# Attention over edges: the turn back of the scan moves ahead of the fifth message group and the third group of target-score products

## The chip, the cores and the metric

The kernel runs on one core of a Trainium2 chip. The metric is the device time of one execution in microseconds (us). Several executions were timed and one more was recorded by the hardware profiler; every duration below comes from that recorded one.

The engines are named as the profile names them: PE is TensorE (its weight loads stand apart as PEld), DVE is VectorE, ACT is ScalarE, POOL is GpSimd, SP is SyncE, which here only starts DMAs. Each engine works through its own instruction stream in order and waits on semaphores for the others.

## The reference

The program is a graph network of two layers with 3125 nodes and 100000 edges, sorted by target. The change concerns one piece of the second layer: attention over edges, with 8 heads of 32 numbers and 8 edge types.

```python
def _L1_gnn_ref(x, W, attn_src, attn_dst, edge_index, edge_type):
    h_all = jnp.einsum('nf,rof->rno', x, W).reshape(r, n, h, d)
    h_src = h_all[edge_type, src]
    h_dst = h_all[edge_type, dst]
    scores = jnp.einsum('ehd,hd->eh', h_src, attn_src) + jnp.einsum('ehd,hd->eh', h_dst, attn_dst)
    scores = jnp.where(scores > 0, scores, NEG_SLOPE * scores)
    amax = jnp.maximum(jax.ops.segment_max(scores, dst, num_segments=n), 0.0)
    w = jnp.exp(scores - amax[dst])
    denom = jax.ops.segment_sum(w, dst, num_segments=n) + 1e-12
    w = w / denom[dst]
    msg = h_src * w[..., None]
    out = jax.ops.segment_sum(msg, dst, num_segments=n)
```

For each edge a score per head is made from its source's and its target's row, its maximum over the edges of a target is subtracted, and the source's row, weighted by the exponential, is added up by target. Everything around it (two graph convolutions, two mixing layers, two expert layers) is the same before and after.

## The kernel before

`attend` does this piece. The edges stand in 784 chunks of 128, one edge to a partition. They are worked off in 28 **parts** of 28 chunks (`NPART`, `PART`); since the edges are sorted, the targets of a part fit into 128 lanes. The loop over parts is a pipeline written out by hand on each engine: in iteration p, from -1 to 27, TensorE adds up the messages of part p, VectorE and TensorE make the maxima of part p + 1 (called n on VectorE), and TensorE makes the target scores of part p + 2.

What each part takes, by the names in the code:

- **The gather** (`RowGather.fetch`, L2470): GpSimd issues an indirect DMA for each chunk, which brings the rows of its 128 source nodes (256 numbers and 8 source scores) into one of three ring buffers (`RING`). The ring's memory is shared with earlier stages, hence the names `relations_or_ring`, `tables_or_ring` and `xn_or_ring`. Before the first chunk of a group of four it waits on `used` until the messages of three parts earlier have read that slot.
- **Target scores** (`own_scores`): with the one-hots of a chunk's targets (`ohT`, made by VectorE at L2708) TensorE picks the targets' scores, one product of 128x64 per chunk (L2610), in 7 groups of four (`MG`, `MGRP`). After the seventh group VectorE picks the edge's type out of them (L2712 to L2726) and adds the gathered source scores (`scores`, L2736, which waits until the part's rows have landed, and L2739).
- **Maxima by a scan**: TensorE turns the scores so that edges run along the free axis (`flip`, L2618). VectorE scans forward and backward (L2751, L2759). Between the scans the ends of the runs go through TensorE as a row (`to_row`, L2625), VectorE (`between_runs`, L2765 to L2770) and TensorE as a column (`to_column`, L2629). Then TensorE turns the result back (`flip_back`, L2634, the **turn back**) and VectorE subtracts the maxima from the scores (`below_greatest`, L2782 to L2785).
- **Weights**: ScalarE takes the exponentials (`shares`, L2577, L2579); VectorE multiplies the gathered rows by them (`weigh`, L2801, seven instructions).
- **Messages** (`messages`, L2647): for each chunk a product of a one-hot of its targets' lanes (`oh`, 128x128) with the weighted rows (128x264), added up in `acc` over the part, again in seven groups of four. After the last product of a group TensorE adds one to `used`. `add_carry` (L2652) adds what a target carries over from the part before; ScalarE copies the total, `take_last` (L2657) takes the last target's sum out of it, and SP stores it.
- **The one-hots** `oh` have one buffer. VectorE makes group q of the next part (`onehots(n, q)`, L2810) over group q of the part that TensorE is adding up, so it waits until that group has been read:

```python
v.wait_ge(used, (p - 1) * MG + q + 1)
```

VectorE's stream in an iteration, from the second scan on: `scan_again`, `onehots(n, 3)`, `below_greatest(n)`, `onehots(n, 4)`, `weigh(n)`, `own_scores(n + 1)`, `scores(n + 1)`. Groups 5 and 6 of the one-hots follow in the next iteration.

TensorE's stream alternates steps of the scan with groups of products that can run while VectorE works on the scan. Before the change the end of an iteration reads: `to_column(p + 1, 1)`, own group 2 of part p + 2, message group 4 of part p, turn back of part p + 1, own groups 3 to 6, message groups 5 and 6, carry, `take_last`. Groups are counted from 0, so own group 2 is the third and message group 4 the fifth.

Of the kernel before, what the change touches and what calls it, by code (L numbers as in the profile page):

```python
# [2474 lines left out]
def attend(g, name, c, near_rows, targets, sums, gaps, gather, ahead, oh, masked):  # L2475
# [8 lines left out]
    with ExitStack() as ctx:  # L2484
# [40 lines left out]
        def slots(p):  # L2525
            return gather.slots[p % RING]
# [4 lines left out]
        with nc.Block() as block:  # L2531
            @block.gpsimd
            def _(pl):
                for n in range(ahead, NC):
                    p, j = n // PART, n % PART
                    if j % MGRP == 0 and p >= RING:
                        pl.wait_ge(used, (p - RING) * MG + j // MGRP + 1)
                    gather.fetch(n)
# [57 lines left out]
            @block.tensor  # L2596
            def _(pe):
                def own_scores(p, *groups):
                    if p >= NPART:
                        return  # L2600
                    for q in groups:
                        if q == 0:
                            pe.wait_ge(near_in[p % 2], 16 * (p // 2 + 1))
                            pe.wait_ge(ohT_ready, 2 * p + 1)
                            if p:
                                pe.wait_ge(own_ready, p)
                        if q == half // MGRP:
                            pe.wait_ge(ohT_ready, 2 * p + 2)
                        for j in range(q * MGRP, (q + 1) * MGRP):
                            mm = nc.tensor.matmul(po[:, j // bank, j % bank * sc:(j % bank + 1) * sc],  # L2610
                                                  ohT[:, j * P:(j + 1) * P], near[:, p % 2, :], start=True, stop=True)
                        if q == MG - 1:
                            mm.then_inc(own_sum, 1)

                def flip(p):
                    pe.wait_ge(st_ready, p + 1)
                    for k in range(2):
                        mm = nc.tensor.transpose(pseq[0:PH, k * P:(k + 1) * P],  # L2618
                                                 st[:, p % 2, k, :, :].rearrange("p h r -> p (h r)"), c.ident)
                    mm.then_inc(turned, 1)  # L2620

                def to_row(p, k):
                    pe.wait_ge(ends, 2 * p + k + 1)
                    end = (2 * P - 1, 0)[k]
                    nc.tensor.transpose(prow, s[:, end:end + 1], c.ident[0:PH, 0:PH]).then_inc(row_out, 1)  # L2625

                def to_column(p, k):
                    pe.wait_ge(into_in, 2 * p + k + 1)
                    nc.tensor.transpose(pcol, into, c.ident[0:1, 0:1]).then_inc(col_out, 1)  # L2629

                def flip_back(p):
                    pe.wait_ge(scanned, p + 1)
                    for k in range(2):
                        mm = nc.tensor.transpose(pback[:, k * PH:(k + 1) * PH], s[:, k * P:(k + 1) * P],  # L2634
                                                 c.ident[0:PH, 0:PH])
                    mm.then_inc(back, 1)

                def messages(p, q):
                    n = p * MG + q
                    if q == 0:  # L2640
                        pe.wait_ge(share_ready, p + 1)
                        if p:
                            pe.wait_ge(total_ready, p)
                    pe.wait_ge(oh_ready, n + 1)
                    pe.wait_ge(msg_ready, n + 1)
                    for j in range(q * MGRP, (q + 1) * MGRP):
                        mm = nc.tensor.matmul(acc[:, 0:RW], oh[:, j, :], slots(p)[:, j, :], start=j == 0, stop=False)  # L2647
                    mm.then_inc(used, 1)

                def add_carry(p):  # L2650
                    pe.wait_ge(carry_ready, p + 1)
                    nc.tensor.matmul(acc[:, 0:RW], c.ident[0:1, 0:P], carry, start=False, stop=True).then_inc(summed, 1)  # L2652

                def take_last(p):
                    pe.wait_ge(total_ready, p + 1)
                    pe.wait_ge(msg_ready, MG * min(p + 2, NPART))
                    nc.tensor.matmul(pcar[0:1, 0:RW], c.part_last[:, p:p + 1], total, start=True, stop=True  # L2657
                                     ).then_inc(carried, 1)

                def nothing(*_):  # L2660
                    pass
                gaps.turn_flag(pe, pseq)
                own_scores(0, *range(MG))
                for p in range(-1, NPART):
                    more = p + 1 < NPART
                    of_this = messages if p >= 0 else nothing
                    if more:
                        flip(p + 1)
                    own_scores(p + 2, 0)
                    of_this(p, 0)  # L2670
                    if more:
                        to_row(p + 1, 0)
                    of_this(p, 1)
                    if more:
                        to_column(p + 1, 0)
                    own_scores(p + 2, 1)
                    of_this(p, 2)
                    if more:
                        to_row(p + 1, 1)
                    of_this(p, 3)  # L2680
                    if more:
                        to_column(p + 1, 1)
                    own_scores(p + 2, 2)
                    of_this(p, 4)
                    if more:
                        flip_back(p + 1)
                    own_scores(p + 2, 3, 4, 5, 6)
                    of_this(p, 5)
                    of_this(p, 6)
                    if p >= 0:  # L2690
                        add_carry(p)
                        take_last(p)
# [874 lines left out]
```

## Time and profile before

| | us |
|---|---|
| median of 3 runs | 3812.36 (3807.86 to 3814.38) |
| the profiled execution, whole | 3810.18 |
| its span, first to last instruction | 3808.5 |
| stage of attention over edges, first own product to last `take_last` | about 2433 to 3445 |
| TensorE, VectorE, GpSimd busy over the span | 2993.7, 2063.0, 1170.9 |

A row of the timeline gives the start and the length of one instruction, or of a run of like ones merged (x tells how many records), and in brackets how long the engine had stood idle before it and what released it. A float32 matmul is two records. Matmuls overlap, so a merged row of TensorE can end after the next one starts. A row of a stretch gives the busy time of PE, PEld, DVE, ACT and POOL in that order, and PEclk, the granted TensorE clock: 1.00 is 2.4 GHz and 0.50 is 1.2 GHz.

### The profile page before, as it was taken

The page shows a single profiled execution, that of the slowest core. Times are in us where ns is not written, and L with a number is a line of the kernel's source. Part 1 is how long each engine was busy: PE and PEld are TensorE (multiplying, and loading weights), DVE is VectorE, ACT ScalarE, POOL GpSimd, SP SyncE. Part 2 cuts the span into 40 slices and gives each one's busy share as a digit, 9 for nine tenths or more (in the row PEclk, how much of TensorE's full clock was granted, in tenths as well). Part 3 has the DMA queues.
Part 4 walks back from the last instruction along what each step waited for, and adds up shares of the span by engine and source line. Part 5 has one row for each costly group of instructions (what it writes and reads, how often), then busy time and mean ns, then how long its engine had stood idle before and what let it go on. Part 6 is the DMA issues. An engine that isn't in the chain of part 4 may idle for free. (4 is left out here: it accounts for less than half of the span.)

```text
span 3808.5 us, 47338 instructions
## 1 busy us (share of the span) xinstructions
PE 2993.7 (79%) x13799; PEld 2298.6 (60%) x13800; DVE 2063.0 (54%) x5095; ACT 773.5 (20%) x1562; POOL 1170.9 (31%) x1204
## 2 busy tenths in 40 slices
PE   2899979997998965599996799577767666666797
PEld 1576758885886753388885354466546455453484
DVE  6999943332333456000003675588877777774345
ACT  0122212221222233133221232100000000003232
POOL 3820000000000001500003100777777777750505
PEclk8999989998999975699997899688878787776899
DMA  2722244544442001411222523444444444433224
GB/s 77 284 116 95 97 121 127 129 112 116 137 121 69 0 1 45 142 61 55 77 77 66 112 118 114 131 137 138 138 129 136 138 129 137 129 90 98 75 85 111
DMA packets 321691, 406.51 MB, mean 107 GB/s; under 512 B 42535, under 2 KB 261520, under 8 KB 318128
## 3 DMA queue, kind: packets, MB, share of 16 engines
q1 hardware_dynamic: 249536, 227.87, 19.0%
q0 software_dynamic: 55792, 159.24, 14.9%
q10 hardware_dynamic: 16256, 18.10, 1.5%
q8 instruction: 51, 0.84, 0.1%
q14 instruction: 56, 0.46, 0.0%
HBM read 282.57 MB, written 122.54 MB: 106 GB/s over the span
## 5 line engine op out<-in xcount | busy, mean ns | idle before, releaser
L496 PE MATMUL counts_acc<-onehot_lo,onehot_key 128*128 128x400 bf16 x2000 | 364.5, 338 | 44.8 <-DVE onehot_key L478 44.7
L2470 POOL DMA_INDIRECT relations_or_ring<-relation_rows,table_row x280 | 280.7, 1003 | 343.3 <-SPq L2244 258.3
L475 DVE TENSOR_SCALAR onehot_lo<-node_ids,source_lo 128x800 bf16<-128x800 int16 x1000 | 356.7, 427 | 0.0
L496 PEld LDWEIGHTS counts_acc<-onehot_lo,onehot_key 128*128 128x128 bf16 x2000 | 268.2, 139 | 145.2 <-DVE onehot_key L478 84.5
L607 PE MATMUL agg_agg<-xn_or_ring,agg_slab 128*128 128x257 f32 x1250 | 277.3, 381 | 26.2 <-DMA agg_slab<-edge_counts 26.2
L607 PE MATMUL agg_agg<-x_gnn,agg_slab 128*128 128x257 f32 x1250 | 278.4, 382 | 19.0 <-DMA agg_slab<-edge_counts 19.0
L1238 DVE TENSOR_SCALAR ffn_xe<-ffn_pt,xn_or_ring 128x256 f32<-128x256 f32 x60 | 29.9, 539 | 456.5 <-PE ffn_pt L1199 456.5
L2470 POOL DMA_INDIRECT xn_or_ring<-relation_rows,table_row x252 | 253.1, 1005 | 76.8 <-issue 75.3
L2470 POOL DMA_INDIRECT tables_or_ring<-relation_rows,table_row x252 | 251.1, 996 | 80.8 <-issue 75.9
L607 PEld LDWEIGHTS agg_agg<-xn_or_ring,agg_slab 128*128 128x128 f32 x1250 | 237.6, 190 | 61.8 <-DMA agg_slab<-edge_counts 26.3
L607 PEld LDWEIGHTS agg_agg<-x_gnn,agg_slab 128*128 128x128 f32 x1250 | 238.4, 191 | 55.4 <-DMA agg_slab<-edge_counts 19.7
L2610 PE MATMUL att_po<-att_near,att_onehotT 128*128 128x64 f32 x1568 | 229.0, 306 | 27.8 <-issue 21.8
L2610 PEld LDWEIGHTS att_po<-att_near,att_onehotT 128*128 128x128 f32 x1568 | 215.9, 220 | 39.3 <-issue 38.5
L1213 PE MATMUL ffn_ph<-ffn_xe,wide_w 128*128 128x256 f32 x960 | 220.1, 388 | 9.0 <-ACT ffn_h L1255 7.6
L731 POOL TENSOR_TENSOR x_residual<-x_residual,agg_z 128x256 f32 (+1 forms) x25 | 18.1, 726 | 660.6 <-issue 384.9
L1222 PE MATMUL ffn_py<-wide_w,ffn_h 128*128 128x256 f32 x960 | 216.2, 384 | 5.1 <-ACT ffn_h L1255 5.1
L641 DVE TENSOR_SCALAR agg_inv<-agg_agg 128x1 f32<-128x1 f32 x50 | 7.9, 158 | 378.1 <-PE agg_agg L607 378.1
L1213 PEld LDWEIGHTS ffn_ph<-ffn_xe,wide_w 128*128 128x128 f32 x960 | 186.2, 195 | 38.2 <-ACT ffn_h L1255 10.0
L1222 PEld LDWEIGHTS ffn_py<-wide_w,ffn_h 128*128 128x128 f32 x960 | 181.2, 191 | 34.7 <-issue 10.9
L1094 POOL DMA_INDIRECT coll_got<-expert_rows_out,slots x50 | 49.0, 980 | 471.6 <-SPq L1071 456.7
L2618 PE MATMUL att_pseq<-ident,att_scores 128*112 128x128 f32 x56 | 18.9, 440 | 220.0 <-DVE att_scores L2739 220.0
L2106 PE MATMUL tab_po<-relations_or_ring,tables_or_ring 128*128 128x512 f32 (+1 forms) x500 | 186.9, 529 | 0.0
(507 smaller groups left out, 5266.5 us busy)
## 6 DMA issues: line engine op xcount, KB each, us to landing
agg_slab<-edge_counts SPq DMA_DIRECT2D x50, 1600.0 KB, 8.0
edge_counts<-counts_out SPq DMA_DIRECT2D x100, 400.0 KB, 2.3
relation_rows<-tables_or_ring SPq DMA_DIRECT2D x25, 1056.0 KB, 3.9
att_targets<-targets SPq DMA_DIRECT2D x28, 896.0 KB, 5.2
wide_w<-L_ffn_W ACTq DMA_DIRECT2D x14, 1024.0 KB, 7.1
expert_rows_in<-blank_rows POOLq DMA_DIRECT2D x34, 256.0 KB
expert_rows_out<-blank_rows POOLq DMA_DIRECT2D x33, 256.0 KB
ffn_xin<-expert_rows_in SPq DMA_DIRECT2D x31, 256.0 KB
```

Of the source, the lines that this page charges most:

```text
L475: nc.vector.tensor_scalar(oh_lo[:, k, j, :], c.nodes[:, 0:LO], lo[:, ds(at + j, 1)], None, ALU.is_equal)
L496: mm = nc.tensor.matmul(acc[:, k, h, 0:HALF_LO], oh_key[:, k, :, j], oh_lo[:, k, j, h * HALF_LO:(h + 1) * HALF_LO], start=False, stop=Fals ...
L607: mm = nc.tensor.matmul(pa[:, b, 0:D + 1], slab[:, b, k * P:(k + 1) * P], xn[:, k, 0:D + 1], start=(k == 0), stop=(k == NT - 1))
L731: nc.gpsimd.tensor_tensor(tile_of(add_to, t), tile_of(add_to, t), z[:, b, :], ALU.add).then_inc(added, 1)
L1094: nc.gpsimd.indirect_dma_start(got[:, t % depth, k, :], None, rows_out, bass.IndirectOffsetOnAxis(ap=slots[:, k, t:t + 1], axis=0)).then_i ...
L1213: mm = nc.tensor.matmul(ph[:, m % 4, 0:UNIT], w1s[:, b, k, m * P:(m + 1) * P], xe[:, k, :], start=(k == 0), stop=(k == KT - 1))
L1222: mm = nc.tensor.matmul(py[:, s, 0:D], h[:, m, s * P:(s + 1) * P], w2s[:, b, m, :], start=(m == 0), stop=(m == mt - 1))
L1238: ins = nc.vector.tensor_scalar(xe[:, k, :], pt[:, k * UNIT:(k + 1) * UNIT], ln[0][:, k, ds(e, 1)], ln[1][:, k, ds(e, 1)], ALU.mult, ALU.add)
L2106: mm = nc.tensor.matmul(po[:, at % depth, 0:w], stT[:, t % 2, k, :], wt[:, k, n * MMN:n * MMN + w], start=(k == 0), stop=(k == KT - 1))
L2470: self.nc.gpsimd.indirect_dma_start(self.slots[p % RING][:, j, :], None, self.rows_of, bass.IndirectOffsetOnAxis(ap=self.c.row[:, n:n + 1] ...
L2610: mm = nc.tensor.matmul(po[:, j // bank, j % bank * sc:(j % bank + 1) * sc], ohT[:, j * P:(j + 1) * P], near[:, p % 2, :], start=True, sto ...
L2618: mm = nc.tensor.transpose(pseq[0:PH, k * P:(k + 1) * P], st[:, p % 2, k, :, :].rearrange("p h r -> p (h r)"), c.ident)
```

## The change

Two calls move behind the turn back: own group 2 joins groups 3 to 6, and message group 4 comes after them.

```diff
--- before.py
+++ after.py
@@ -2680,11 +2680,10 @@
                     of_this(p, 3)
                     if more:
                         to_column(p + 1, 1)
-                    own_scores(p + 2, 2)
-                    of_this(p, 4)
                     if more:
                         flip_back(p + 1)
-                    own_scores(p + 2, 3, 4, 5, 6)
+                    own_scores(p + 2, 2, 3, 4, 5, 6)
+                    of_this(p, 4)
                     of_this(p, 5)
                     of_this(p, 6)
                     if p >= 0:
```

The instruction streams show it. TensorE's in iteration 0, before, from message group 2 on (L2610 are own products, L2647 messages, L2634 the turn back; x4 is one group):

```order
L2647 MATMUL att_acc<-relations_or_ring,mixing_or_onehot 128x264 x4
L2625 MATMUL att_pseq<-ident,att_scan 1x112
L2647 MATMUL att_acc<-relations_or_ring,mixing_or_onehot 128x264 x4
L2629 MATMUL att_pseq<-ident,att_into 112x1
L2610 MATMUL att_po<-att_near,att_onehotT 128x64 x4
L2647 MATMUL att_acc<-relations_or_ring,mixing_or_onehot 128x264 x4
L2634 MATMUL att_pseq<-ident,att_scan 128x112 x2
L2610 MATMUL att_po<-att_near,att_onehotT 128x64 x16
L2647 MATMUL att_acc<-relations_or_ring,mixing_or_onehot 128x264 x8
L2652 MATMUL att_acc<-att_carry,ident 128x264
```

The same stretch of TensorE's stream after the change:

```order
L2647 MATMUL att_acc<-relations_or_ring,mixing_or_onehot 128x264 x4
L2625 MATMUL att_pseq<-ident,att_scan 1x112
L2647 MATMUL att_acc<-relations_or_ring,mixing_or_onehot 128x264 x4
L2629 MATMUL att_pseq<-ident,att_into 112x1
L2634 MATMUL att_pseq<-ident,att_scan 128x112 x2
L2610 MATMUL att_po<-att_near,att_onehotT 128x64 x20
L2647 MATMUL att_acc<-relations_or_ring,mixing_or_onehot 128x264 x12
L2652 MATMUL att_acc<-att_carry,ident 128x264
```

The turn back stands right behind `to_column`, then come 20 own products in one piece, then 12 messages in one piece, the first four of which are message group 4.

VectorE's stream in iteration 0, before, from the second scan to the next part's scores:

```order
L2759 SCALAR_TENSOR_TENSOR att_scan<-run_far,att_first,att_scan 112x256
L2810 TENSOR_TENSOR mixing_or_onehot<-node_ids,att_prel 128x512
L2782 TENSOR_SCALAR att_greatest<-att_pseq 128x224
L2783 SCALAR_TENSOR_TENSOR att_old<-att_old,first_gap,att_greatest 1x8
L2785 TENSOR_TENSOR att_less<-att_scores,att_greatest 128x224
L2810 TENSOR_TENSOR mixing_or_onehot<-node_ids,att_prel 128x512
L2801 TENSOR_TENSOR tables_or_ring<-tables_or_ring,att_pshare 128x4x256 x7
L2712 TENSOR_TENSOR att_of_type<-type_f,relations 128x224
```

After the change it is the same stream (each line number is one less). The second L2810 is `onehots(n, 4)`; its wait is for message group 4, which on TensorE now stands behind the 20 own products. GpSimd's, ScalarE's and SP's streams are the same too.

## Rows read from the trace of the kernel before

**Rows 1.** Who waited, VectorE, 2433 to 3415 us: total us, times, longest.
```profile
DVE att_row L2765 <- PE att_pseq L2625: 73.0, 54, 2.5
DVE att_greatest L2782 <- PE att_pseq L2634: 36.7, 27, 1.4
```

**Rows 2.** Line 2470, GpSimd's gather, whole run: who waited for it (us, times).
```profile
  DVE att_scores L2736: 67.5, 19
```

**Rows 3.** VectorE's timeline: start us, us, engine, line, names, [idle before <-releaser].
```profile
2477.71 0.54 DVE L2736 TENSOR_TENSOR att_scores<-tables_or_ring,att_own 128x224 f32<-128x224 f32 x1
...
2708.29 0.54 DVE L2736 TENSOR_TENSOR att_scores<-xn_or_ring,att_own 128x224 f32<-128x224 f32 x1
...
2742.34 0.54 DVE L2736 TENSOR_TENSOR att_scores<-relations_or_ring,att_own 128x224 f32<-128x224 f32 x1 [0.92 <-DMA relations_or_ring<-relation_rows,table_row]
...
3403.01 0.54 DVE L2736 TENSOR_TENSOR att_scores<-relations_or_ring,att_own 128x224 f32<-128x224 f32 x1 [5.46 <-DMA relations_or_ring<-relation_rows,table_row]
```

**Rows 4.** GpSimd's timeline, same columns, two of its row gathers.
```profile
2485.47 0.95 POOL L2470 DMA_INDIRECT relations_or_ring<-relation_rows,table_row  x1 [0.30 <-PE att_acc L2647]
...
3398.81 0.95 POOL L2470 DMA_INDIRECT relations_or_ring<-relation_rows,table_row  x1 [0.30 <-issue]
```

**Rows 5.** VectorE's timeline, same columns, from 2683 to 2728 us.
```profile
2683.54 0.26 DVE L2765 COPY att_row<-att_pseq 1x112 f32<-1x112 f32 x1 [1.56 <-PE att_pseq L2625]
...
2708.86 0.39 DVE L2739 SCALAR_TENSOR_TENSOR att_scores<-att_scores 128x224 f32<-128x224 f32 x1
...
2716.65 0.26 DVE L2765 COPY att_row<-att_pseq 1x112 f32<-1x112 f32 x1 [2.47 <-PE att_pseq L2625]
...
2723.67 0.75 DVE L2759 TENSOR_TENSOR_SCAN att_scan<-run_far,att_first,att_scan 112x256 f32<-112x256 bf16 x1
...
2726.54 0.39 DVE L2782 TENSOR_SCALAR att_greatest<-att_pseq 128x224 f32<-128x224 f32 x1 [1.40 <-PE att_pseq L2634]
...
2727.53 0.68 DVE L2810 TENSOR_TENSOR mixing_or_onehot<-node_ids,att_prel 128x512 f32<-128x512 int16 x1
2728.24 8.00 DVE L2801 TENSOR_TENSOR xn_or_ring<-xn_or_ring,att_pshare 128x1024 f32<-128x1024 f32 x7
```

**Rows 6.** TensorE's timeline, same columns, 2709 to 2734 us.
```profile
2709.31 0.67 PE L2618 MATMUL att_pseq<-ident,att_scores 128*112 128x128 f32 x2 [5.05 <-DVE att_scores L2739]
...
2712.53 3.83 PE L2647 MATMUL att_acc<-tables_or_ring,mixing_or_onehot 128*128 128x264 f32 x8
...
2723.22 0.21 PE L2629 MATMUL att_pseq<-ident,att_into 1*112 1x1 f32 x1
2723.37 1.10 PE L2610 MATMUL att_po<-att_near,att_onehotT 128*128 128x64 f32 x8
2724.31 2.00 PE L2647 MATMUL att_acc<-tables_or_ring,mixing_or_onehot 128*128 128x264 f32 x8
2726.14 0.36 PE L2634 MATMUL att_pseq<-ident,att_scan 112*128 112x112 f32 x2
2726.34 3.70 PE L2610 MATMUL att_po<-att_near,att_onehotT 128*128 128x64 f32 x32
2729.87 3.78 PE L2647 MATMUL att_acc<-tables_or_ring,mixing_or_onehot 128*128 128x264 f32 x16
```

**Rows 7.** Stretches: length, busy us (xinstructions) by engine, PEclk, DMA, GB/s.
```profile
2726.20:2729.90 3.70, 3.70 (x36) 3.70 (x34) 3.26 (x6) 1.16 (x3) 2.78 (x4) 1.00 0.38 105
...
2460.60:2469.40 8.80, 8.80 (x42) 8.72 (x42) 8.31 (x13) 1.16 (x3) 6.67 (x8) 0.50 0.41 109
...
2501.50:2504.90 3.40, 1.45 (x6) 0.66 (x4) 3.40 (x5) 0.38 (x1) 2.48 (x4) 1.00 0.45 136
2504.90:2508.30 3.40, 1.04 (x2) 0.11 (x2) 3.26 (x6) 0.00 (x0) 2.50 (x3) 0.50 0.47 123
```

**Rows 8.** TensorE's timeline, as rows 6, in the stage's first iteration.
```profile
2460.24 0.25 PE L2629 MATMUL att_pseq<-ident,att_into 1*112 1x1 f32 x1 [1.22 <-DVE att_into L2770]
...
2462.55 6.95 PE L2610 MATMUL att_po<-att_near,att_onehotT 128*128 128x64 f32 x32
```

## Prediction

> **What bounds the kernel now.** The change touches one stage alone, the attention over edges (`attend`), so the page's busy shares of whole engines say little. I read that stage, from about 2433 to 3446 us, in three views, and then one part of it instruction by instruction. First, who VectorE waits for [rows 1]: its two named waits for TensorE are `att_row` (73.0 us) and `att_greatest` (36.7 us, 27 times). Second, the gather of the edges' rows, which GpSimd issues [rows 2]: VectorE waited 67.5 us for it, in 19 parts. Third, when `scores` (L2736) starts in each part [rows 3]: part 1 at 2477.71 and part 8 at 2708.29 with no gather wait, part 9 at 2742.34 with the first one, part 27, the last, at 3403.01 after a wait of 5.46. The 26 parts between the first and the last of these took 925.3 us, 67.5 of it gather, so VectorE's own chain needs (925.3 - 67.5) / 26 = 32.99 us a part; the seven parts without a wait agree, (2708.29 - 2477.71) / 7 = 32.94. The gather's pace is (3403.01 - 2742.34) / 18 = 36.70 us. So VectorE starts 29 us behind the gather (2477.71, where the line of landings traced back from 3403.01 has 3403.01 - 26 x 36.70 = 2448.8), catches up at part 9 and then waits about 3.5 us in each part. **The end of the stage is set by the gather, and VectorE has 67.5 us in hand over 26 parts, 2.6 us a part.** That allowance is what the change is paid from.
>
> **Where the gather itself waits.** GpSimd issues row after row from before the stage to 3398.81, and where a slot has to come free (the row at 2485.47, which names L2647) the gap before it is the same 0.30 us as at the last one [rows 4]. It is held by nothing that the change moves, as long as the message groups finish within the ring of three parts. The fifth message group is about 5 us later in the change, but GpSimd reaches its slots 16 rows, some 21 us, after those of the first group, which is not moved. Nothing comes or goes here.
>
> **The change, part by part.** No instruction is added or taken away; in 26 iterations (those that make the scores of parts 2 to 27) TensorE's stream is put in another order. Each float32 matmul stands as two records, so x8 is a group of four. I work it through in the part of 2708.29.
>
> (1) *The turn back comes earlier.* Now TensorE, after `to_column` at 2723.22, runs own group 2 and message group 4, 0.94 + 1.83 us from start to start, and only at 2726.14 the turn back (L2634) [rows 6]. VectorE had ended its second scan at 2723.67 + 0.75 = 2724.42 and stood 1.40 us in front of L2782 [rows 5]. In the change TensorE waits for the scan. A step of TensorE that was waiting starts 0.06 us after the VectorE instruction that frees it (L2739 ends at 2709.25, L2618 starts at 2709.31 [rows 5, 6]), so the turn starts at 2724.48. The 1.40 us in front of L2782 is gone, since the one-hot of group 3, some 0.7 us that follow the scan, covers the turn. Alone that would be a gain of 1.4 us a part, 36 us of VectorE's time.
>
> (2) *VectorE waits one instruction later, and longer.* `onehots(n, 4)` (L2810, at 2727.53 [rows 5]) overwrites the one-hots that message group 4 of the part before reads, and waits on `used` for it. Before, that group was done ahead of the turn; now it stands behind 20 target-score products. From the turn: 2724.48 + 0.20 to the first product (2726.14 to 2726.34 in the rows), 20 products at the pace of the 16 (2726.34 to 2729.87, 3.53 us, so 4.41), and the group's 2.00 us [rows 6]: 2731.09, and 0.04 until VectorE sees it (turn ends 2726.50, L2782 starts 2726.54). `onehots(n, 4)` thus starts at 2731.13 in place of 2727.53, **3.60 us later, with the gain of (1) already in it**. Behind it in VectorE's queue stand `weigh` (L2801), the selection of own scores and `scores` of the next part, so all of them move, and TensorE's `flip` with them.
>
> (3) *What hides it.* The gather wait does, up to 2.6 us a part. 26 x 3.60 = 93.6, less 67.5, is **+26.1 us**: VectorE's chain then needs 36.59 us a part, as long as the gather's 36.70, but it starts 29 us behind and never catches up. The end moves to 2477.71 + 26 x 36.59 = 3429.1. The gather's wait should vanish altogether.
>
> (4) *Message groups 5 and 6, the carry, `take_last`.* They follow group 4 as before. TensorE would end groups 5 and 6 at about 2731.1 + 3.8 = 2734.9 and the carry under 1 us later [rows 6], and `take_last` still waits for the end of `weigh`, at 2728.24 + 8.00 + 3.60 = 2739.8 [rows 5]: covered by 4 us. If that cover went, TensorE would set the part, which (5) comes nowhere near. The stores and loads that SP issues behind the totals are up to 4 us later a part, with a whole part's time in hand. In the last two iterations there are no own products; the turn saves under 1 us there and the group's wait takes it back: nothing.
>
> (5) *TensorE's clock.* TensorE now idles from about 2723.43 to 2724.48, then has 4.6 us with only the turn and own products. Both levels stand in the trace [rows 7]: at 1.00 (2.4 GHz) through 2726.20 to 2729.90, own products that came straight behind messages; 0.50 (1.2 GHz) through 2460.60 to 2469.40, own products only, with gaps of 1.22 us before them [rows 8]; and in 2501.50 to 2504.90 the level was 1.00 with TensorE busy 1.45 of 3.40 us, and 0.50 right behind it. The new stretch lies between these: more idle than the first, less than the last. The Trainium skill (TensorE: Matmul & The Clock Gate, "A second HAM failure mode: psum-queue depth-cycling") says that short idles between groups of matmuls, when they are frequent enough, make the clock swing between its levels. By that rule the stretch loses the clock often, by the 2726 row never; the two sums are the upper bound below and the +26.1.
> The price of a loss: 16 own products took 6.95 us at the low level [rows 8] against 3.70, 0.20 each; a message group 3.83 against 2.00 [rows 6]. All 20 and the group: 4.1 + 1.8 = 5.9 us. The level was still up some microseconds into such a stretch in the third row, so I take half the products (2.0) and two thirds of the group (1.2), 3.2 us, all of it on VectorE's wait. How often: the wait in front of `att_row`, which is TensorE's slow start, is 2.47 in one part and 1.56 in another [rows 5], so the level changes fall at several places of a part. Bounds are none and all 26; I take one part in three, 8.7 x 3.2 = **+27.7 us**.
>
> Sum: 26.1 + 27.7 = +53.8 us on the profiled execution's 3810.2 (its span is 3808.5) gives **3864 us, 1.4% slower**. The median of the runs, 3812.4, lies 2.2 us above that execution, well inside the range.
>
> **Rivals.**
> *The clock holds.* Own products kept it at 1.00 for 3.7 us, and 1.05 us of idle is about half of the 3.40 - 1.45 = 1.95 us of the stretch behind which it did fall [rows 7]. Then only +26.1 remains: 3836 us.
> *The clock is lost in every part.* 26 x 5.9 + 26.1 = +180, 3990 us. Against it: half of the new stretch's neighbours are messages, with TensorE fully busy.
> *Not slower.* The delay fits into the gather wait. The place is the start of a part: TensorE's slow start costs VectorE 2.47 us in front of `att_row`. Should the new order move the level so that this start runs at 1.00, up to 2.47 of the 3.60 come back and 1.1 is left, under the 2.6 from which the gather sets the end: 3810 us. It decides at 1.0 us given back. Against it: `weigh` ends later, so the idle ahead of `flip` does not shrink. If in addition the earlier turn were worth more than I think, the tail could give a few us, a small chance of a gain.
> *The change does nothing.* The order of TensorE's stream does change in each part, and the wait on `used` counts groups in that order, so this is left out.
>
> **How the numbers follow.** Clock lost in some parts 0.52 (3864), clock holds 0.30 (3836), not slower 0.12 (3810, a quarter of it a gain), lost in nearly all 0.06 (3990). The range leaves out the last, most of the third, and the edge of the others: from 3829 (the delay 3.3 in place of 3.6 us, clock held: 26 x 0.3 = 7.8 less than 3836) to 3880 (one in two parts lost: 13 x 3.2 = 41.6 on 3836, and 2 for the runs' median). A measurement of this kernel can tell about 0.2%, 7.6 us, from no change: faster 0.03, same 0.09, slower 0.88.
>
> **What would show it.** In the changed kernel's profile: no wait of `att_greatest` for L2634; a wait of some 4 to 5 us in front of one of the seven L2810 one-hots in each part, ended by `att_acc` (L2647); the gather wait at L2736 gone or nearly; the starts of `scores` 36 to 40 us apart from the first parts on; the 20 own products at about 4.6 us in most parts and 6 to 9 in some, with the granted clock at 0.50 there. I am wrong if the gather wait stays near 60 us (the delay is not on VectorE's chain), or if the own products run at 1.00 in all parts (the rival of 3836).

## The result, and the profile after

The changed kernel takes 3864.8 us in the median of 7 runs (3858.2 to 3876.5), the kernel before 3811.2 in 8 runs (3806.4 to 3814.4): a ratio of 1.0145, interval 1.0132 to 1.0158. It is slower by 54 us.

The profiled execution of the changed kernel took 3875.8 us, 65.6 above the 3810.2 of the one before, and so lies at the slow end of its own runs; why these differ is explained below. Its page:

```profile
span 3874.2 us, 47338 instructions
...
PE 3040.1 (78%) x13799; PEld 2333.2 (60%) x13800; DVE 2058.6 (53%) x5095; ACT 772.8 (20%) x1562; POOL 1189.3 (31%) x1204
```

The same instructions run; TensorE is busy 46 us longer and GpSimd 18 us, VectorE is not. In the stage, line numbers from L2683 on are one less than before. What VectorE waited for in the stage (total us, times, longest):

```profile
DVE mixing_or_onehot L2809 <- PE att_acc L2647: 170.7, 27, 9.4
DVE att_row L2764 <- PE att_pseq L2625: 74.4, 54, 2.7
...
DVE att_first L2756 <- PE att_pseq L2629: 9.1, 37, 0.5
```

Against [rows 1], the 36.7 us in front of `att_greatest` are gone, `att_row` is as it was, and a new wait stands at the one-hots, ended by the messages. Against [rows 2], no wait for the gather is left at all. The first and the last start of `scores` that answer to [rows 3], from VectorE's timeline (start us, us, instruction):

```profile
2477.50 0.54 DVE L2735 TENSOR_TENSOR att_scores<-tables_or_ring,att_own 128x224 f32<-128x224 f32 x1
...
3469.45 0.53 DVE L2735 TENSOR_TENSOR att_scores<-relations_or_ring,att_own 128x224 f32<-128x224 f32 x1
```

From part 1 to part 27 it now takes 991.95 us, 38.15 a part, and the last `scores` starts 66.4 us later than before; what follows takes 404.7 us to the end of the span, against 405.5. So the whole difference arises in these 26 parts.

One part, VectorE first (in brackets the idle time before an instruction and what ended it):

```profile
2839.86 0.75 DVE L2758 TENSOR_TENSOR_SCAN att_scan<-run_far,att_first,att_scan 112x256 f32<-112x256 bf16 x1
2840.65 0.69 DVE L2809 TENSOR_TENSOR mixing_or_onehot<-node_ids,att_prel 128x512 f32<-128x512 int16 x1
2841.25 0.38 DVE L2781 TENSOR_SCALAR att_greatest<-att_pseq 128x224 f32<-128x224 f32 x1
...
2841.92 0.39 DVE L2784 TENSOR_TENSOR att_less<-att_scores,att_greatest 128x224 f32<-128x224 f32 x1
2847.45 0.69 DVE L2809 TENSOR_TENSOR mixing_or_onehot<-node_ids,att_prel 128x512 f32<-128x512 int16 x1 [5.14 <-PE att_acc L2647]
```

and TensorE's timeline over the same time:

```profile
2839.42 0.21 PE L2629 MATMUL att_pseq<-ident,att_into 1*112 1x1 f32 x1
2840.67 0.41 PE L2634 MATMUL att_pseq<-ident,att_scan 112*128 112x112 f32 x2 [1.04 <-DVE att_scan L2758]
2840.92 4.59 PE L2610 MATMUL att_po<-att_near,att_onehotT 128*128 128x64 f32 x40
2845.34 5.56 PE L2647 MATMUL att_acc<-relations_or_ring,mixing_or_onehot 128*128 128x264 f32 x24
```

The turn starts 0.06 us after the scan, and `att_greatest` follows the one-hot without a wait, 0.64 us after the scan's end where it was 2.12 in [rows 5]. Then VectorE stands 5.14 us in front of `onehots(n, 4)`, through the 20 own products and the first of the three message groups. In 16 of the 26 parts the wait is 5.1 us. In the other 10 it is 8.4 (six) or 9.3 to 9.4 (four). One of those, TensorE's timeline:

```profile
2762.87 0.41 PE L2634 MATMUL att_pseq<-ident,att_scan 112*128 112x112 f32 x2 [1.04 <-DVE att_scan L2758]
2763.12 6.91 PE L2610 MATMUL att_po<-att_near,att_onehotT 128*128 128x64 f32 x40
2769.82 6.57 PE L2647 MATMUL att_acc<-tables_or_ring,mixing_or_onehot 128*128 128x264 f32 x24
```

and the stretches ahead of the turn and behind it in both parts (length, busy us and instructions of PE, PEld, DVE, ACT, POOL, granted clock, DMA share, GB/s):

```profile
2748.00:2754.80 6.80, 5.99 (x19) 4.57 (x19) 4.59 (x8) 0.60 (x3) 5.58 (x5) 0.50 0.47 123
2754.80:2763.20 8.40, 7.36 (x41) 5.82 (x39) 7.06 (x17) 0.00 (x0) 6.24 (x8) 1.00 0.56 191
2763.20:2765.00 1.80, 1.80 (x19) 1.80 (x18) 1.25 (x4) 0.45 (x1) 1.50 (x2) 1.00 0.46 110
2765.00:2770.00 5.00, 5.00 (x26) 5.00 (x25) 0.00 (x0) 0.70 (x3) 3.78 (x5) 0.50 0.39 106
...
2826.00:2833.30 7.30, 6.88 (x20) 5.58 (x21) 4.66 (x11) 0.61 (x3) 5.39 (x5) 0.50 0.61 194
2833.30:2841.00 7.70, 6.66 (x37) 5.21 (x35) 6.16 (x14) 0.00 (x0) 5.97 (x6) 1.00 0.47 130
2841.00:2845.50 4.50, 4.50 (x42) 4.50 (x42) 1.24 (x4) 1.16 (x3) 3.28 (x5) 1.00 0.34 90
```

The same 40 records take 6.91 us in the one and 4.59 in the other: some 2 us into the own products the granted clock falls from 1.00 (2.4 GHz) to 0.50 (1.2 GHz). Before that it had risen at 2754.8 in this part, 8.0 us ahead of the end of the second scan (2762.81), and at 2833.3 in the other, 7.3 us ahead of it (2840.61).

### The profile page after: what moved, and what is told of

Its sections match the earlier page's. It is cut to its first block and busy times, and to the rows that moved or that the text cites. A ratio compares the mean times of both kernels' runs of the same rounds, so it can differ in the third digit from the quotient of the medians.

```text
span 3874.2 us, 47338 instructions
## 1 busy us (share of the span) xinstructions
PE 3040.1 (78%) x13799; PEld 2333.2 (60%) x13800; DVE 2058.6 (53%) x5095; ACT 772.8 (20%) x1562; POOL 1189.3 (31%) x1204
## 5 line engine op out<-in xcount | busy, mean ns | idle before, releaser
L2470 POOL DMA_INDIRECT xn_or_ring<-relation_rows,table_row x252 | 252.2, 1001 | 90.6 <-issue 74.4
L607 PEld LDWEIGHTS agg_agg<-xn_or_ring,agg_slab 128*128 128x128 f32 x1250 | 238.5, 191 | 61.9 <-DMA agg_slab<-edge_counts 26.1
L2610 PE MATMUL att_po<-att_near,att_onehotT 128*128 128x64 f32 x1568 | 246.7, 327 | 27.8 <-issue 21.9
L2610 PEld LDWEIGHTS att_po<-att_near,att_onehotT 128*128 128x128 f32 x1568 | 236.9, 240 | 38.9 <-issue 38.5
L2809 DVE TENSOR_TENSOR mixing_or_onehot<-node_ids,att_prel 128x512 f32<-128x512 int16 x196 | 132.1, 686 | 175.5 <-PE att_acc L2647 170.7
```

Source lines behind the costliest of these rows:

```text
L607: mm = nc.tensor.matmul(pa[:, b, 0:D + 1], slab[:, b, k * P:(k + 1) * P], xn[:, k, 0:D + 1], start=(k == 0), stop=(k == NT - 1))
L2470: self.nc.gpsimd.indirect_dma_start(self.slots[p % RING][:, j, :], None, self.rows_of, bass.IndirectOffsetOnAxis(ap=self.c.row[:, n:n + 1] ...
L2809: nc.vector.tensor_tensor(oh[:, group(q), :], c.nodes[:, 0:P].rearrange("p (o n) -> p o n", o=1).to_broadcast([P, MGRP, P]), rel[:, group( ...
```

## Experiments

Theory A: the time is the place of message group 4 in TensorE's stream, since VectorE waits for it with all of the part's remaining work behind the wait; the gather's slack of 67.5 us is used up first, and lost clock adds to the wait. Rivals: the idle and the clock alone (B), the own products that end later (C), TensorE ending the part too late (D).

**1. Message group 4 right behind the turn.** Against the changed kernel:

```diff
                         flip_back(p + 1)
-                    own_scores(p + 2, 2, 3, 4, 5, 6)
                     of_this(p, 4)
+                    own_scores(p + 2, 2, 3, 4, 5, 6)
```

> The changed kernel, but message group 4 stands right behind the turn back and ahead of the 20 own products. Theory A (VectorE's one-hot of group 4 waits for message group 4, and the time is that group's place in TensorE's stream): the group ends about 2.2 us after the turn starts, VectorE needs 1.7 us from there to the one-hot, so a wait of about 0.5 us at L2809 in place of the 5.1 to 9.4 of the changed kernel; VectorE's chain is back under 33 us a part, the gather wait at L2735 comes back with some 70 us or more, and the time is 3811 us (3806 to 3817). Theory B (the 1 us in which TensorE idles ahead of the turn, and the clock it loses by it, is the cost): the idle is still there, so 3835 to 3865.

Measured: 0.9998 of the kernel before (0.9988 to 1.0007), 3806.9 against 3808.1 us. What VectorE waited for:

```profile
DVE att_scores L2735 <- DMA relations_or_ring<-relation_rows,table_row: 32.1, 7, 5.4
DVE att_scores L2735 <- DMA xn_or_ring<-relation_rows,table_row: 28.7, 7, 5.4
DVE att_scores L2735 <- DMA tables_or_ring<-relation_rows,table_row: 27.7, 6, 5.4
DVE mixing_or_onehot L2809 <- PE att_acc L2647: 17.6, 27, 0.7
```

The whole loss is gone, though TensorE idles ahead of the turn as in the changed kernel. One part of TensorE's timeline:

```profile
2832.33 0.41 PE L2634 MATMUL att_pseq<-ident,att_scan 112*128 112x112 f32 x2 [1.04 <-DVE att_scan L2758]
2832.58 1.96 PE L2647 MATMUL att_acc<-tables_or_ring,mixing_or_onehot 128*128 128x264 f32 x8
2834.37 4.57 PE L2610 MATMUL att_po<-att_near,att_onehotT 128*128 128x64 f32 x40
```

The own products run at 1.00 in all 26 parts, so the idle alone costs nothing; but order and clock went together here, and what each costs (B) is left to experiments 4 and 9. The gather wait is 88.5 us, 21 more than in [rows 2]: VectorE has gained some 0.8 us a part and gives it all to the gather.

**2. Own group 2 alone behind the turn.** Against the changed kernel:

```diff
+                    of_this(p, 4)
                     if more:
                         flip_back(p + 1)
                     own_scores(p + 2, 2, 3, 4, 5, 6)
-                    of_this(p, 4)
```

> Half of the change: only own group 2 goes behind the turn, message group 4 stays ahead of it. Theory A: no wait at L2809, the wait for the turn at L2782 shrinks from 1.40 to about 0.4 us, the gather sets the end: 3811 us (3806 to 3817). Theory B: no idle ahead of the turn, so 3811 as well. Theory C (the own products end later, and VectorE's selection of own scores at L2719 waits for them): over 3830 and a wait at L2719 for att_po in each part.

Measured: 0.9994 (0.9985 to 1.0004). No wait at the one-hots, 13.6 us at `att_greatest` over 27 parts, and none at L2719 beyond the one of 10.4 us that the stage's first part has in every kernel here. C falls: that own group 2 comes behind the turn costs nothing here.

**3. Message group 4 alone behind the turn.** Against the changed kernel:

```diff
+                    own_scores(p + 2, 2)
                     if more:
                         flip_back(p + 1)
-                    own_scores(p + 2, 2, 3, 4, 5, 6)
+                    own_scores(p + 2, 3, 4, 5, 6)
                     of_this(p, 4)
```

> The other half: own group 2 stays ahead of the turn, message group 4 goes behind own group 6. TensorE has 0.94 us of work where it idled 1.05. Theory A with the clock lost by the idle ahead of the turn: the wait at L2809 is 5.13 - 0.9 = about 4.2 us in every part and never 8; less the 1.40 at L2782 that goes this is 2.8 us a part, 26 x 2.8 - 67.5 = +6 us, 3817 (3812 to 3822). Theory A with the clock lost by the long stretch without messages, idle or not: some 7 to 10 parts wait 3 to 4 us more, +25 to +35 on that, 3840 to 3852.

Measured: 1.0012 (1.0003 to 1.0021), 3813.8 against 3808.1 us, +5.7. VectorE's wait:

```profile
DVE mixing_or_onehot L2810 <- PE att_acc L2647: 110.0, 27, 4.2
```

Every one of the 26 parts waits 4.2 us, none longer, and the gather wait is zero. The worked 26 x 2.8 - 67.5 = +6 is met within 2 us. Most of a 73 us delay is paid from the slack. The clock holds through the own products in all 26 parts; whether for the work ahead of the turn, this run alone can't say (see step (5) below).

**4. The one-hot of group 4 behind `weigh`.** TensorE as in the changed kernel, VectorE:

```diff
-                    onehots(n, 4)
                     if n < NPART:
                         weigh(n)
+                    onehots(n, 4)
```

> The changed kernel with one line moved on VectorE: the one-hot of group 4 comes after weigh, whose 8.0 us cover even the longest wait of 9.4 less 1.0. TensorE's stream is that of the changed kernel. Theory A (the cost is what is queued behind that wait on VectorE): the wait is gone but for under 1 us in parts with a clock loss, VectorE's chain is about 31.7 us a part, the gather sets the end again: 3811 us (3805 to 3817). Theory D (TensorE itself ends its part too late, by the idle and the clock): 3850 to 3865, with waits for TensorE elsewhere (L2719 or L2764).

Measured: 0.9992 (0.9983 to 1.0001), 3805.8 against 3808.1 us. VectorE's waits:

```profile
DVE att_scores L2735 <- DMA relations_or_ring<-relation_rows,table_row: 32.7, 7, 5.5
...
DVE mixing_or_onehot L2809 <- PE att_acc L2647: 5.9, 6, 1.0
```

TensorE still runs the changed order, and in six parts it is so late that even the 8 us of `weigh` leave a rest of about 1 us, but nothing of it reaches the end. The clock falls among the own products in 14 of the 26 parts and costs nothing. D falls, and with it B: neither the idle nor the clock costs time here once VectorE does not wait for it. The cost is what stood behind the wait on VectorE, and one line takes it away.

**5 and 6. A lighter gather, under the kernel before and under the changed one.** From part 3 on four of 28 chunks are not gathered (their slots keep old rows, `scores` waits for that many fewer landings, and the result is not the reference's); of the edit, the gather's part:

```diff
-                    gather.fetch(n)
+                    if p < RING or j < 24:
+                        gather.fetch(n)
```

> The kernel before, but from part 3 on GpSimd gathers 24 of 28 chunks of a part (the other four keep old rows, so the result is not the reference's; only the gather's pace is meant). The gather then needs about 24 x 1.31 = 31.5 us a part, less than VectorE's 33.0. If VectorE has 67.5 us in hand in the kernel before: the gather wait vanishes and the time falls by about 67.5 to 3744 us (3738 to 3750). If the gather wait were only a wait that others would take over: 3780 to 3811.

> The changed kernel with the same lighter gather (from part 3 on 24 of 28 chunks, the result is not the reference's). If the gather no longer matters in the changed kernel: 3865 us as it was (3855 to 3877), and against the kernel before with the lighter gather 26 x 3.73 = 97 us plus 3.65 for each part that loses the clock, 120 to 135 in all. If the gather still set a part of its time: under 3850.

Measured: the kernel before falls to 0.9828 (0.9813 to 0.9843), 3746.0 us, 66 us less, and its gather wait to zero. The changed kernel gains nothing: 3876.1 us in the median of 4 runs (3858.1 to 3887.2), 1.0155 of the kernel before with its full gather. So the gather did set the end before, with 67 us in hand for VectorE, and does not now. Without that cushion the change costs 130 us.

**7. The changed kernel, a second profile.**

> The changed kernel unaltered, a second profile. The first one had 16 parts with 5.13 us at L2809 and 10 with 8.4 to 9.4, and took 3875.8; the time without any loss should be 3810.2 + 26 x 3.73 - 67.5 = 3839.7, each lost part 3.65 more. So the time should be 3840 + 3.65 x (number of long waits), within 3 us: 3858 with 5, 3865 with 7, 3876 with 10. If the runs differ for another reason, the count will not fit.

Measured: 3868.2 us. The wait at the one-hots:

```profile
  PE att_acc L2647: 162.4, 27
```

Eight of these are over 8 us, so the count gives 3840 + 8 x 3.65 = 3869.2. With 10 in the first profile (3875.8), and 12 in experiment 6 (3885.3), the order of the times is the order of the counts. So the profiled runs differ in how many parts lose the clock; the other runs have no profile.

**8. Another end for the kernel before.** What follows the last landing is a tail, and in it TensorE stood in front of `take_last` of part 26 and only then ran the last part's messages:

```profile
3426.98 1.04 PE L2657 MATMUL att_pshare<-att_total,part_last 128*1 128x264 f32 x2 [5.67 <-DVE relations_or_ring L2801]
3427.95 15.36 PE L2647 MATMUL att_acc<-relations_or_ring,mixing_or_onehot 128*128 128x264 f32 x56
```

(the kernel before). Against it:

```diff
+                    if p == NPART - 1:
+                        take_last(p - 1)
                     if p >= 0:
                         add_carry(p)
+                    if p >= 0 and p != NPART - 2:
                         take_last(p)
```

> The kernel before with another order at its end alone: take_last of part 26 comes after the messages of part 27. In the kernel before TensorE stands 5.7 us in front of that take_last, which waits for the whole of weigh, and then runs all 56 records of the last messages in 15.4 us. If the end of the stage is the gather's last landing plus this tail, the messages run while weigh does and the stage ends some 10 us sooner: 3801 us (3798 to 3804). If VectorE's last one-hots (groups 5 and 6) hold the messages back all the same: 3808 to 3812.

Measured: 0.9978 (0.9969 to 0.9987), 3803.2 against 3812.1 us. TensorE's timeline of this kernel:

```profile
3423.14 12.70 PE L2647 MATMUL att_acc<-relations_or_ring,mixing_or_onehot 128*128 128x264 f32 x56 [0.52 <-issue]
3435.77 0.61 PE L2657 MATMUL att_pshare<-att_total,part_last 128*1 128x264 f32 x2
```

The messages run while VectorE still weighs, and the kernel is faster than the one before by 9 us: behind the last landing an order of instructions does move the end.

**9. The idle ahead of the turn filled.** Against the changed kernel, own group 1 once more, same operands and result:

```diff
+                    own_scores(p + 2, 1)
                     if more:
                         flip_back(p + 1)
```

> The changed kernel, but own group 1 is multiplied a second time (same operands, same place, same result) between to_column and the turn back, so that TensorE works 0.94 us where it idled 1.05; the 20 own products and message group 4 behind the turn stay as they are. If the idle is what costs the clock: no wait over 6 us at L2810, 5.1 in all 26 parts, and the time is that of the changed kernel without a loss, 3840 us (3835 to 3845), 1.0075 of the kernel before. If the stretch without messages costs the clock, idle or not: 8 to 12 waits of 8.4 to 9.4 us remain, or more since the stretch is 0.94 us longer in products, and the time is 3865 us or above.

Measured: 1.0091 (1.0076 to 1.0107), 3846.5 us, 1.5 above the range given. The wait, and TensorE in one part:

```profile
DVE mixing_or_onehot L2810 <- PE att_acc L2647: 134.1, 27, 5.1
```

```profile
2567.82 1.10 PE L2610 MATMUL att_po<-att_near,att_onehotT 128*128 128x64 f32 x8
2568.93 0.41 PE L2634 MATMUL att_pseq<-ident,att_scan 112*128 112x112 f32 x2
2569.18 4.59 PE L2610 MATMUL att_po<-att_near,att_onehotT 128*128 128x64 f32 x40
```

All 26 waits are 5.13 us, and the own products run at 1.00 in all 26 parts. Four useless products a part make the kernel faster, by 18 us between the medians (0.54% or 20 us between the ratios). B falls once more: without any loss of clock behind the turn, 35 us are left (3846.5 against 3811.1). Beside the changed kernel this reads its two terms apart, 35 us for the order and 18 to 20 for the clock. With experiment 1, the clock's fall took both the 1.04 us of idle and the own products right behind it; neither alone did it here.

**10. Orders 4 and 8 together.**

> Two orders together: the changed kernel with the one-hot of group 4 behind weigh (which gave 0.9992 of the kernel before) and with take_last of part 26 behind the messages of part 27 (which gave 0.9978). The gather sets the end up to its last landing, and the second touches only what comes after: 0.997 of the kernel before, 3800 us against 3811, if the two add up; 0.9978 if the earlier turn gives nothing in the tail.

Measured: 0.9987 (0.9978 to 0.9996), 3805.8 against 3811.1 us. This is above both values given. The whole times did not add up, and the intervals of 8 and 10 overlap, so it is open whether 4 adds anything behind 8. The last `scores` starts at 3405.85 in its profile, at 3404.91 in that of 8 and at 3400.30 in that of 4: this start moves by more between profiles than the 3 us that order 4 gave. Behind it, to the end of the span, there are 405.5 us in the kernel before, 404.3 with order 4, 397.4 with order 8 and 396.9 with both: in the tail, order 8 gives 7 to 8 us either way.

## Why the prediction was close, and which terms were not

The bound, as step (3) had it: VectorE has 67.5 us in hand, the change uses all of it, and the gather wait goes to zero. Experiment 5 gives that cushion as 66 us, and the changed profile has no gather wait left. That nothing changes for the gather itself did not hold: GpSimd now waits 47.3 us for message groups (20 times) against 5.2 (17 times) before, and issues its last row at 3436.6 in place of 3398.8. It cost nothing, since VectorE came for these rows later still.

Step (1), the earlier turn: the wait for it is gone, 0.06 us between scan and turn as worked. Experiment 1 shows what it is worth with message group 4 right behind the turn: nothing at the end, and some 0.8 us a part of VectorE's time in place of 1.4, since 0.6 to 0.7 us of waiting stay in front of the one-hot.

Step (2), the new wait: in the right place, and experiments 3, 4 and 9 show that it carries the loss. Its size was short. The delay was put at 3.60 us a part; the wait is 5.13 for the 1.40 that went, 3.73, since the first product starts 0.25 and not 0.20 us after the turn and VectorE sees the end of the group 0.1 us after its last record, not 0.04. From the starts of `scores` the 16 parts without a clock loss are 36.81 us apart in the mean, against 32.99 before, so 3.82 in all. The term is 26 x 3.82 - 67.5 = +32 us instead of +26.1; experiment 9 has 35, with the starts 36.93 us apart.

Step (5), the clock: lost in some parts and not in others, by the idle ahead of the turn together with the own products behind it (experiments 1 and 9). The price taken, 3.2 us, is 40.29 - 36.81 = 3.48 in the 10 parts that lost it, so it was put too low. The count was an estimate of one part in three, 8.7: it is 10, 8 and 12 in three profiles of kernels with this order, and about 6 in the median run, which has no profile, if (53.6 - 32) / 3.48 is read as a count. That the median came out within 1 us of 3864 is therefore partly luck, two errors that cancel: some 6 us too little for the order, and about as much too much for the clock. On the profiled execution, where the sum was made, it was 12 us short: 32 + 10 x 3.48 = 66.8 against 53.8, and 65.6 measured.

The rule cited there from the Trainium skill (TensorE: Matmul & The Clock Gate, "A second HAM failure mode: psum-queue depth-cycling") agrees with these runs in part: with one idle of 1.04 us a part, between groups of products, the clock falls behind the turn in 8 to 12 parts of 26, and with the idle filled in none; but in experiment 1 the same idle stands in every part, with messages behind the turn, and the clock falls there in none.

Which parts lose it, the traces tell. In the changed kernel and in experiments 4, 6, 7 and 10, which have its order on TensorE, the second scan ended 7.65 to 8.49 us after the granted clock had last risen in all 57 parts that lost it behind the turn, and at most 7.58 or at least 8.57 us after in all 73 that kept it. In that stretch of time the scan ends in 13 parts of experiment 1 and in 6 of experiment 9, and none of them loses the clock; in experiment 3 it ends there in no part, so that run is no evidence for the idle.

Step (4) held: TensorE ends its carry in time and idles 3.8 to 4.7 us in front of `take_last`. Of the rivals, "the clock holds" is the time of experiment 9 with its idle filled, 3846.5 us, and not of this kernel. "Not slower" needed TensorE's start of a part to become faster; the wait at `att_row` is 74.4 us against 73.0, so nothing was given back.

Open is what sets how long before the scan's end the clock rises in a given part, and with it why one run has 8 losses and another 10. No kernel was tried that would settle it.

## What to carry to other kernels

Before work is moved behind a step to bring that step forward, look for who waits for the moved work, not only who waits for the step: here the 1.4 us gained at the turn came back as a wait of 5.1 us a few instructions later, because a buffer was freed behind 20 products that nobody was waiting for yet. A wait of a busy engine for a gather is a cushion with a size, and a delay is to be set against the whole of it first: 73 us of delay cost 6 (experiment 3), 99 to 102 cost 32 to 35 (26 x 3.82, and experiment 9). And where a wait on a buffer to be overwritten has a piece of work behind it that doesn't need the buffer, change the two around: with 8 us of such work the wait here fell from 170.7 us to 5.9, and none of the rest reached the end.

## What was not expected of the hardware

Multiplying four products a second time into an idle of 1 us made the kernel 18 to 20 us faster, since TensorE's clock then held at 1.00 through the own products in all 26 parts. The granted clock fell not at the idle but some 2 us behind it, while TensorE was busy without a gap (1.00 in 2763.20 to 2765.00, 0.50 from 2765.00 to 2770.00), so a row of slow products need not have its cause in that row.
